# Forty edge slots in place of a hundred, a bracket from sorted sample values, and W in four pieces

## What was changed

Each partition of 100 edges now keeps slots for 40 edges that are no loops. An edge is packed in one 32-bit code (`FEW`, source shifted left by 14, target), loops become zero, and five MAX8 with four replacements take the 40 largest codes in order; edges that find no slot raise the flag that a crowded group raised before. All work on ranks, groups and the table runs over 40 slots in place of 100; the degree counts still run over 100. The table is filled right behind the degree counts, and the low parts of W's first two chunks come behind it. W is loaded in four transfers with a semaphore each, and the bias as 8 rows of 128, turned on TensorE. The bracket is the mean over partitions of the 22nd and the 19th largest sampled value, from three MAX8, two replacements and one matmul in place of the 16 rounds.

```diff
+CK = 40
+FEW = 0x50000000
-SLO, SHI = float(round(SRANK * 1.08)), float(round(SRANK * 0.92))
-SBITS = 16
+NTH_LO, NTH_HI = 22, 19
...
-                sp.dma_start(wn[:, :, :], w_in.rearrange("(k p) d -> p k d", p=P)).then_inc(s_w, 16)
-                sp.dma_start(bn[:, :], b_in.rearrange("(k p) -> p k", p=P),
-                             allow_slow_non_contiguous=True).then_inc(s_w, 16)
+                for n in range(4):
+                    sp.dma_start(wn[:, 2 * n:2 * n + 2, :],
+                                 w_in[2 * n * P:(2 * n + 2) * P, :].rearrange("(k p) d -> p k d", p=P)).then_inc(s_w[n], 16)
+                sp.dma_start(bn[:, :], b_in.rearrange("(k p) -> k p", p=P)).then_inc(s_b, 16)
...
-                act.wait_ge(s_w, 32)
                 for k in range(DC):
+                    act.wait_ge(s_w[k // 2], 16)
...
-                    for e in range(EC):
-                        last = nc.tensor.matmul(ptab[:, :], hot_lo[:, e, :], vals[:, e, :, :].rearrange("p a t -> p (a t)"),
-                                                start=(e == 0), stop=(e == EC - 1))
+                    for e in range(CK):
+                        last = nc.tensor.matmul(ptab[:, :], hot_rank[:, e, :], vals[:, e, :, :].rearrange("p a t -> p (a t)"),
+                                                start=(e == 0), stop=(e == CK - 1))
...
                 last.then_inc(s_deg, 1)
+                fill_table()
                 pe.wait_ge(s_abs, 2)
...
                     if d == 2:
-                        fill_table()
                         turn_ternary()
...
+                st.link(v.tensor_tensor(loop[:, :], ei[:, 0, :], ei[:, 1, :], ALU.is_equal))
+                v.tensor_scalar(code[:, 0, :], ei[:, 0, :], 14, FEW, ALU.logical_shift_left, ALU.bitwise_or)
...
+                v.tensor_tensor(code[:, 0, :], code[:, 0, :], ei[:, 1, :], ALU.bitwise_or)
+                st.link(v.tensor_scalar(code[:, 1, :], loop[:, :], -1.0, None, ALU.add, ALU.add, accum_out=lost[:, 0:1]))
+                st.link(v.tensor_tensor(code[:, 0, :], code[:, 0, :], code[:, 1, :], ALU.bitwise_and))
+                left, kept = code[:, 0, :].bitcast(F32), few[:, :].bitcast(F32)
+                for n in range(0, CK, 8):
+                    st.link(v.max(kept[:, n:n + 8], left))
+                    if n + 8 < CK:
+                        st.link(v.match_replace(out=left, in_to_replace=kept[:, n:n + 8], in_values=left, imm_value=0.0))
...
-                low(0)
-                low(1)
                 dve.wait_ge(s_slots, 1)
...
                 st.link(v.tensor_scalar(edge_key[:, :], tab[:, 2, :], -1.0, None, ALU.add))
+                low(0)
+                low(1)
...
-                for k in range(-1, SAMPLE + 3):
+                for k in range(-1, SAMPLE + 2):
                     step(Tile(0, k))
+                turn_over(Tile(0, SAMPLE + 3))
+                multiply(Tile(0, SAMPLE + 2), range(DC - 1))
                 pe.wait_ge(S["y_low_ready"], SAMPLE + 3)
-                for n in range(DC):
-                    find.sum_up(pe, zT[SUMS][:, 0:2], n)
-                    multiply(Tile(0, SAMPLE + 3), [n])
-                for n in range(DC, SBITS):
-                    find.sum_up(pe, zT[SUMS][:, 0:2], n)
+                pe.wait_ge(S["sample_sorted"], 1)
+                nc.tensor.matmul(zT[SUMS][:, 0:8], ones[:, :], best[:, 16:24], start=True, stop=True)\
+                    .then_inc(S["sample_summed"], 1)
+                multiply(Tile(0, SAMPLE + 2), [DC - 1])
                 pe.wait_ge(S["bracket_ready"], 1)
-                turn_over(Tile(0, SAMPLE + 4))
-                for k in range(SAMPLE + 4, LO):
+                for k in range(SAMPLE + 3, LO):
                     step(Tile(0, k))
...
-                    for n in range(SBITS):
-                        find.round(dve, st, zT[SUMS][:, 0:2], n, lambda cnt, thr: v.tensor_scalar(
-                            mask[:, 0:SAMPLE * 16], sam[:, :], thr, None, ALU.is_ge, ALU.add, accum_out=cnt), first=(n == 0))
+                    for n in range(0, 16, 8):
+                        st.link(v.max(best[:, n:n + 8], sam[:, :]))
+                        st.link(v.match_replace(out=sam[:, :], in_to_replace=best[:, n:n + 8], in_values=sam[:, :],
+                                                imm_value=-1.0))
+                    v.max(best[:, 16:24], sam[:, :]).then_inc(S["sample_sorted"], 1)
+                    dve.wait_ge(S["sample_summed"], 1)
+                    for n, nth in enumerate((NTH_LO, NTH_HI)):
+                        v.tensor_scalar(brk[:, n:n + 1], zT[SUMS][:, nth - 17:nth - 16], 1.0 / P, None, ALU.mult)
```

More of the change, by code:

```diff
@@ L46 @@
 RANK2 = N * H - 636799
-SRANK = RANK1 * SAMPLE * P / N
-SLO, SHI = float(round(SRANK * 1.08)), float(round(SRANK * 0.92))
-SBITS = 16
+NTH_LO, NTH_HI = 22, 19
 NPAD = TILES * P
@@ L195, in build @@
         ei = sb(c, "ei", [EP, 2, EC], I32)
-        parts = sb(c, "parts", [EP, 6, EC], I32)
-        fl = sb(c, "fl", [EP, 6, EC])
+        parts = sb(c, "parts", [EP, 2, EC], I32)
+        fl = sb(c, "fl", [EP, 2, EC])
         loop = sb(c, "loop", [EP, EC])
-        group = sb(c, "group", [EP, EC], BF16)
-        two = sb(c, "two", [EP, 7, EC, 2], BF16)
+        both = sb(c, "both", [EP, 2, EC, 2], BF16)
+        code = sb(c, "code", [EP, 2, EC], I32)
+        few = sb(c, "few", [EP, CK], I32)
+        lost = sb(c, "lost", [EP, 2])
+        few_parts = sb(c, "few_parts", [EP, 4, CK], I32)
+        group = sb(c, "group", [EP, CK], BF16)
+        two = sb(c, "two", [EP, 5, CK, 2], BF16)
         base_two = sb(c, "base_two", [EP, PAIRS, 2], BF16)
@@ L204, in build @@
         hot_hi = room[:, :].rearrange("p (c t) -> p c t", t=2 * TILES)
-        vals = room[:, 0:EC * 3 * PAIRS].rearrange("p (c a t) -> p c a t", a=3, t=PAIRS)
+        vals = sb(c, "vals", [EP, CK, 3, PAIRS], BF16)
         G16 = G[0:EP, :].bitcast(BF16)
[L208 to L211, removed]
+        hot_g = G16[:, 0:PAIRS * CK].rearrange("p (t c) -> p t c", c=CK)
+        hot_c = G16[:, PAIRS * CK:2 * PAIRS * CK].rearrange("p (c t) -> p c t", t=PAIRS)
+        run = G16[:, 2 * PAIRS * CK:3 * PAIRS * CK].rearrange("p (t c) -> p t c", c=CK)
+        hot_rank = G16[:, 3 * PAIRS * CK:3 * PAIRS * CK + CK * P].rearrange("p (c t) -> p c t", t=P)
+        ends = sb(c, "ends", [EP, 2, PAIRS + 1])
         upper = sb(c, "upper", [EP, EP])
@@ L217, in build @@
         wn = sb(c, "wn", [P, DC, D])
-        bn = sb(c, "bn", [P, DC])
+        bn = sb(c, "bn", [DC, P])
         wsum = sb(c, "wsum", [P, DC])
@@ L226, in build @@
         w2q = sb(c, "w2q", [P, DC, 2, H], BF16)
-        junk = sb(c, "junk_prep", [P, D], BF16)
+        junk = cand2[:, :].bitcast(BF16)[:, 0:D]
         pw = [ps(c, f"pw{i}", [P, D]) for i in range(2)]
@@ L230, in build @@
         ptab = ps(c, "ptab", [P, 3 * PAIRS])
-        pcnt = ps(c, "pcnt", [P, 96])
+        pcnt = ps(c, "pcnt", [P, 112])
         pt = ps(c, "pt", [P, D], BF16)
-        s_edges, s_w, s_small, s_tab = (sem(c, n) for n in ("edges_in", "w_in", "weights_in", "tables_out"))
+        s_edges, s_b, s_small, s_tab = (sem(c, n) for n in ("edges_in", "b_in", "weights_in", "tables_out"))
+        s_w, s_bt = [sem(c, f"w_in{i}") for i in range(4)], sem(c, "b_turned")
         s_const = sem(c, "constants_ready")
@@ L360, in _ @@
                 pe.wait_ge(s_tot, 1)
-                nc.tensor.matmul(pcnt[0:EP, 0:PAIRS], upper[:, :], ends[:, 1, :], start=True, stop=True)
-                nc.tensor.matmul(pcnt[:, 48:48 + PAIRS], ones[0:EP, :], ends[:, 1, :],
+                nc.tensor.matmul(pcnt[0:EP, 0:PAIRS], upper[:, :], ends[:, 1, 0:PAIRS], start=True, stop=True)
+                nc.tensor.matmul(pcnt[:, 48:49 + PAIRS], ones[0:EP, :], ends[:, 1, :],
                                  start=True, stop=True).then_inc(s_off, 1)
+                pe.wait_ge(s_b, 16)
+                nc.tensor.matmul(pcnt[:, 96:96 + DC], bn[:, :], identf[0:DC, 0:DC], start=True, stop=True,
+                                 is_transpose=True).then_inc(s_bt, 1)
                 pe.wait_ge(s_hot, 1)
@@ L391, in _ @@
                 dve.wait_ge(s_const, 14)
[L393 to L397, removed]
+                st.link(v.tensor_tensor(loop[:, :], ei[:, 0, :], ei[:, 1, :], ALU.is_equal))
+                v.tensor_scalar(code[:, 0, :], ei[:, 0, :], 14, FEW, ALU.logical_shift_left, ALU.bitwise_or)
+                v.tensor_scalar(parts[:, 0, :], ei[:, 0, :], 7, None, ALU.logical_shift_right)
+                st.link(v.tensor_scalar(parts[:, 1, :], ei[:, 0, :], P - 1, None, ALU.bitwise_and))
+                v.tensor_tensor(code[:, 0, :], code[:, 0, :], ei[:, 1, :], ALU.bitwise_or)
[6 more added lines that the diff above has]
+                        st.link(v.match_replace(out=left, in_to_replace=kept[:, n:n + 8], in_values=left, imm_value=0.0))
+                st.link(v.tensor_scalar(code[:, 1, 0:CK].bitcast(F32), kept, 0.0, None, ALU.is_gt, ALU.add, accum_out=lost[:, 1:2]))
```

(72 more changed lines are left out.)

2 lines of the change are left out of this document (1 added, 1 removed).

## The computation

```python
def gnn(x, row, col, W, b):               # x: 10000 x 1024, W: 1024 x 1024; E = 12500 edges + own loops
    h = x @ W.T + b
    deg = zeros(N).at[row].add(1.0)
    norm = deg[row] ** -0.5 * deg[col] ** -0.5
    return segment_sum(norm[:, None] * h[col], row, N)

def quant_act(x):                         # int8, clipped at the 0.995 quantile of |x|
    s = 127 / max(quantile(abs(x), 0.995), 1e-5)
    return clip(round(x * s), -128, 127) / s

def ffn(x):                               # ternary weights w1: 64 x 1024, w2: 1024 x 64
    h = layernorm(x) * g + b
    h = gelu(quant_act(h) @ ternary(w1).T)
    return quant_act(h) @ ternary(w2).T

x = x + gnn(layernorm(x), src, dst, W, b)
x = x + ffn(layernorm(x))
```

## Where the time went without the edit

| | |
|---|---|
| time, median of 3 | 1497.93 us (1496.65 to 1498.59) |
| profiled execution, its own time | 1495.48 us |
| its span in the trace | 1492.4 us |
| busy PE / VectorE / ScalarE / GpSimd | 1159.6 / 1271.4 / 736.7 / 621.7 us |
| mean granted TensorE clock | 0.886 of 2.4 GHz |

### Profiler output for the unedited kernel

How to read it: one execution, slowest core, us unless ns; L and a number is a source line. 1 busy time by engine, 2 the same in 40 slices (tenths; PEclk the granted TensorE clock), 3 DMA queues, 4 the chain that set the end, 5 groups by cost and what they waited for, 6 DMA issues and landing times. The chain is left out here.

```text
span 1492.4 us, 25119 instructions
## 1 busy us (share of the span) xinstructions
PE 1159.6 (78%) x7548; PEld 637.8 (43%) x7548; DVE 1271.4 (85%) x2717; ACT 736.7 (49%) x969; POOL 621.7 (42%) x387
## 2 busy tenths in 40 slices
PE   0549969899999999999999999999951688313232
PEld 0435525455555555555555555555520476200000
DVE  7856779998899989898899988898857899778887
ACT  5344517565666566666666565656530699300000
POOL 1024514656565656556565656566440133100000
PEclk9769989999999999999999999999975799755555
DMA  5023404344444444444444444444313699689999
GB/s 157 2 98 106 162 30 142 117 154 163 152 159 141 155 142 153 155 156 159 151 166 141 155 141 155 147 148 141 115 60 114 213 372 381 253 338 394 419 419 397
DMA packets 78554, 273.15 MB, mean 183 GB/s; under 512 B 12052, under 2 KB 12052, under 8 KB 78516
## 3 DMA queue, kind: packets, MB, share of 16 engines
q1 hardware_dynamic: 60212, 210.74, 39.7%
q10 hardware_dynamic: 11264, 40.97, 6.7%
q0 software_dynamic: 7040, 21.00, 4.5%
HBM read 149.74 MB, written 122.92 MB: 183 GB/s over the span
## 5 line engine op out<-in xcount | busy, mean ns | idle before, releaser
L842 PE MATMUL prod<-Whi,yhi 128*128 128x512 f16 x1264 | 377.1, 380 | 0.2 <-DVE ylo L931 0.2
L842 PE MATMUL prod<-Wlo,yhi 128*128 128x512 f16 x1264 | 376.7, 380 | 0.0
L842 PE MATMUL prod<-Whi,ylo 128*128 128x512 f16 x1264 | 376.3, 380 | 0.0
L720 POOL TENSOR_TENSOR hs<-hs,lng 128x1024 f32<-128x1024 f32 x79 | 189.0, 2392 | 104.4 <-ACT hs L772 103.6
L713 POOL TENSOR_TENSOR zglo<-zg,zghi 128x1024 f16<-128x1024 f32 x40 | 85.3, 2133 | 297.7 <-ACT zghi L747 258.0
L722 POOL TENSOR_TENSOR hs<-hs,lnb 128x1024 f32<-128x1024 f32 x79 | 188.7, 2388 | 6.2
L842 PEld LDWEIGHTS prod<-Wlo,yhi 128*128 128x128 f16 x1264 | 123.6, 98 | 150.0 <-issue 1.1
L842 PEld LDWEIGHTS prod<-Whi,ylo 128*128 128x128 f16 x1264 | 123.5, 98 | 149.7 <-issue 0.6
L842 PEld LDWEIGHTS prod<-Whi,yhi 128*128 128x128 f16 x1264 | 119.9, 98 | 129.8 <-issue 0.3
L826 PE MATMUL zT<-ident,z 128*128 128x128 f32 x632 | 152.4, 285 | 26.2 <-POOL zglo L713 15.9
L895 DVE SCALAR_TENSOR_TENSOR mask<-vs,brk 128x1024 f32<-128x1024 f32 (+1 forms) x75 | 150.8, 2011 | 1.9 <-ACT vs L781 1.9
(11 more groups left out here) (260 smaller groups left out, 1950.7 us busy)
## 6 DMA issues: line engine op xcount, KB each, us to landing
xs<-in_x SPq DMA_DIRECT2D x78, 512.0 KB, 4.5
x_rows<-x SPq DMA_DIRECT2D x78, 512.0 KB, 2.9
h_rows<-hs SPq DMA_DIRECT2D x78, 512.0 KB, 4.4
h_in<-h_rows SPq DMA_DIRECT2D x78, 512.0 KB, 5.2
x_resident<-x_rows SPq DMA_DIRECT2D x40, 512.0 KB, 14.9
out_rows<-x_resident ACTq DMA_DIRECT2D x40, 512.0 KB, 5.7
o_x<-x_rows SPq DMA_DIRECT2D x38, 512.0 KB, 6.6
out_rows<-o_x ACTq DMA_DIRECT2D x38, 512.0 KB, 6.5
```

The lines of the kernel that those rows point to most:

```text
L720: nc.gpsimd.tensor_tensor(hs[:, b.slot, :], hs[:, b.slot, :], lng[:, :], ALU.mult).then_inc(S["h1_ready"], 1)
L842: last = nc.tensor.matmul(prod[t.odd][:, hh], y[:, t.odd, dd], W[:, d, hh], start=(d == 0 and y is yhi and W is Whi), stop=(d == DC - 1 an ...
```

## On the chip

Run time went down by 2.9%.

The changed kernel takes 1453.13 us in the median of four runs (1451.44 to 1456.81) against 1497.29 us for the kernel before. The ratio is 0.9711, with a 95% interval of 0.9695 to 0.9728: 43.3 us less, or 40.7 to 45.7. The forecast was 1459 us.

What follows compares the result with a forecast made beforehand. The prediction took VectorE's chain to bound the preparation and TensorE running dry to set the bracket's cost. From 1497.9 us it subtracted 18.5 for the preparation and 20 for the bracket, giving 1459 us, range 1451 to 1470.

Steps and rivals of the forecast that it cites:

- VectorE's work over the slots: Preparation: scan, rank one-hots, value products and five further operations keep 0.4 of their time at 40 slots, 19.8 us less.
- Sorting and packing: Preparation: five MAX8, four replacements and the packing of codes, small dependent operations, give back about 5 us.
- Waits removed by loading W in pieces: Preparation: the wait for ScalarE's sums over W, 2.7 us in the trace, goes because they start earlier.
- The wait for the table: Preparation: this 3.5 us wait goes too, since 40 matmuls replace 100.
- the new waits: Preparation: waits for degree roots and for first transposes behind the table may cost 2 us.
- The preparation as a whole: Ahead of the first tile: ternary weights end near 58 instead of 76.5 us, all behind them moving 18 to 19 us.
- a stretch that the forecast left at its length: Behind the preparation: the main loop and the output stage, a chain of transfers, should keep their lengths.
- The bracket: Bracket search after the fourth tile: TensorE runs dry during sixteen dependent rounds; replacing them gives 19 to 21 us back.
- The missing matmuls: Around the bracket's rounds: TensorE issues 42 and 84 matmuls against 126 in a full stretch; 126 missing, 20 us.
- The bubble that was to stay: At the new bracket: small bubbles of 1 to 2 us expected to remain.
- The other side: Quantile search: averaged bracket misses, full search of 31 passes over 79 tiles adds some 4,900 us, about 6,360; slower 0.03.

## Looking back

### Why the prediction was right, and where it was short

The main cause of the 43 us is that VectorE was the engine on the path in both places, and the change took work and waits from it in both: 19.0 us of work over edge slots in the preparation, less 4.5 us for the sorting, and 28.0 us of a pause of 33.2 us at the bracket. Of the gain, some 16 us come from the preparation and some 28 to 29 us from the bracket: with the new bracket alone the kernel took 1466.67 us against 1495.56 before (29.5 us by the ratio), with the new preparation alone 1480.98 us (16.1 us), and the two add up to 45.6 against 43.3 us for both.

**VectorE's work over the slots (forecast 19.8 us less).** Right. The scan, the one-hots, the ranks and the products took 34.0 us over 100 slots and take 15.0 over 40, 19.0 us less. Most keep 0.41 to 0.44 of their time rather than 0.40, the tree of additions, whose steps are short, 0.56. The slope still holds further down: with 32 slots instead of 40 the products of the table end 3.3 us earlier and the first tile 4.0 us. The scan costs the most per element, so it gained the most time: 2.18 ns each in the changed kernel, where the one-hots take 0.55. The Trainium skill, "DVE: opcode table, instruction layouts, handler registers and perf-mode slots", section 6, says that the built-in scan sends its result back to an earlier stage and runs at half throughput. The trace agrees: MAX8 over 1024 f32 elements takes 1.2 ns each, a little over half of the scan's time.

**Sorting and packing (forecast 5 us more).** Right: VectorE reaches the group one-hots at 11.2 instead of 7.0 us, and 0.4 us for the lost edges come behind the scan, 4.5 us in all.

**Waits removed by loading W in pieces (forecast about 3 us, beside 3.5 us for the shorter table).** Right in size. ScalarE starts its row sums at 6.8 instead of 18.8 us. With W in one transfer again it started at 16.6 us, the kernel took 1456.83 us, 4.1 us more by the ratios, and VectorE waited for ScalarE 3.1 us. The other 2.2 us of ScalarE's earlier start are not the pieces': the kernel before waited for the bias, which was loaded by single elements and landed after W, and the forecast named only W. The wait for the table (3.5 us) is gone, and the new waits, forecast at 2 us, are 0.5 and 1.8 us. The Trainium skill, "Perfetto Trace Analysis", section DMA Optimizations, says that splitting a transfer may allow some of it to start sooner, and that where the DMA engines are generally idle the whole may be done sooner. Here they were busy (0.89 of the first 20 us) and it still helped, because the first quarter was there 5 us after its issue and ScalarE sums the chunks one by one.

**The preparation as a whole (forecast 18 to 19 us).** Right for the ternary weights: 57.7 instead of 76.5 us, 18.8 us. At the first tile 17.0 us were left in the profiled execution, as 0.9 us went in the last transposes of W and as much in the start of the tile loop. In two other executions of the same preparation, with TensorE's clock higher around the table, they were 19.5 and 19.7 us. Of these, 3.1 us are given back behind the tile loop, a stretch that the forecast left at its length and that grew from 25.4 to 28.4 us or more in every kernel with the new preparation; the cause of that is open. So the preparation alone gained 16.1 us, 2.4 less than the 18.5 of the sum.

**The bracket (forecast 19 to 21 us): the step that failed.** The mechanism, rounds that pass between two engines, was right, and the term was mis-sized: it measured 28.0 us in the trace. The forecast said that TensorE runs dry there and counted the matmuls missing in two stretches of 20 us. The bound was VectorE. In the kernel before it left the tiles for 33.2 us, and came back to a stretch in which it has more to do than TensorE: it takes 11.7 to 15.7 us a tile for tiles 7 to 11, 14.1 in the mean, against 12.2 for the tiles before, since there it also keeps candidates, of the tiles at hand and of the sampled ones. So nothing of a pause is caught up. The pause is now 5.2 us, and 33.2 - 5.2 = 28.0 us is the whole gain. Two more runs show it. With 15.1 us of useless work on VectorE behind the finished bracket, for which TensorE no longer waits, tile 11 came 15.5 us later and the kernel took 1470.21 us, some 17 us more. With the last wait of that pause cut from 3.5 to 0.9 us tile 11 came 1.4 us earlier, and x1 of tile 6 then waited 0.4 us for TensorE: there the pause stops being the bound. The missing matmuls were a bad measure twice over: 13 of the 126 matmuls that were seen in the two stretches are the small ones of the rounds and no work on tiles, which alone would make it 22 us, and part of TensorE's loss comes later. In the run with the added work TensorE was idle for 8.7 us up to 220 us, while the loss was 15.5. The bubble that was to stay, forecast at 1 to 2 us, is a wait of 3.5 us for the one sum within the pause of 5.2.

**TensorE's clock.** It fell to 0.5 of full speed in the rounds of the kernel before (granted 0.50 from 213 to 225 us, 1.2 GHz), and it would be easy to put the missing 8 us down to that. It isn't so. The rounds themselves took 1.72 us each at the full clock and 1.73 at half of it. And from the end of the bracket to x1 of tile 11 VectorE took 73.5 us with the clock low at first and 73.1 us with the clock at 1.00 throughout.

**The other side (forecast chance 3%, 6,360 us).** The averaged 19th and 22nd largest sample values held the quantile for these inputs: the full search would have added milliseconds. The range of 1451 to 1470 us held, near its lower end, since the bracket gave 8 us more than foreseen and the preparation 2.4 us less.

### What to carry to other kernels

When a serial section interrupts a software pipeline, price it by the time for which the engine that is busiest behind it stays away, and check whether that engine has slack in the tiles that follow; missing work on another engine, counted near the section, understates it. Where one-hots and scans run over padded slots, cutting the slots is worth their share of the operation times almost one to one as long as that engine leads the chain. A wait for another engine (ScalarE's sums over W) weighs more once the waiting engine is quicker, so a load in pieces belongs with the cut. And where a trace shows an engine waiting for inputs, look which transfer lands last: here it was the small bias and not the 4 MB of W.

### What the runs showed of the hardware that was not expected

Two executions of the same preparation differed by TensorE's clock: 40 matmuls of the table took 3.78 us in one and 2.27 us in another, with 0.83 and 1.00 granted between 40 and 50 us, the ternary weights ended at 57.7 and 55.9 us, and the first tile's x1 started at 105.2 and 102.7 us. The Trainium skill, "TensorE: Matmul & The Clock Gate", section What's actually happening, says that the throttled state is the default and activity releases it, and calls the moment variable from run to run; the two traces agree with that. In a preparation whose matmuls come in short bursts this alone makes a couple of microseconds of scatter.

The period of the tile loop changed within a run, without any change in the code: four tiles took 48.0 us up to about tile 41 in the changed kernel and 48.7 behind it, and in the kernel before the same step came at about tile 58. Nothing run here tells why. Against 12.0 us a tile it adds 5.1 us from tile 39 to tile 75 in the changed kernel, and 1.8 us from tile 59 to tile 75 in the kernel before.

A stretch whose code is the same in all kernels, from the last tile to the quantile search, took 3 us longer with the new preparation in every one of six kernels: VectorE's first operation behind the loop waits for TensorE's sequencer 7.5 to 8.0 us instead of 4.6. The cause is open.
